# Down products of the fourth feed-forward layer in three fp32r passes, low halves of the weights on GpSimd

### What is the reference?

```python
def _L3_ffn_ref(hidden_states, w_gate, w_gate_up, w_down, w_sh_gate_up, w_sh_down):
    ...
    x = hidden_states.reshape(-1, orig_shape[-1])
    router_logits = x @ w_gate
    probs = jax.nn.softmax(router_logits, axis=-1)
    topk_w, topk_ids = jax.lax.top_k(probs, TOPK)
    topk_w = topk_w / jnp.sum(topk_w, axis=-1, keepdims=True)
    combine = jnp.sum(topk_w[..., None] * jax.nn.one_hot(topk_ids, E, dtype=x.dtype), axis=1)
    gu = jnp.einsum('th,ehf->etf', x, w_gate_up)
    act = _silu_and_mul(gu)
    eo = jnp.einsum('eti,eih->eth', act, w_down)
    routed = jnp.einsum('te,eth->th', combine, eo)
    shared = _silu_and_mul(x @ w_sh_gate_up) @ w_sh_down
    return (routed + shared).reshape(orig_shape)
    ...
    x = x + _L3_ffn_ref(_layernorm(x, axis=-1), L3_ffn_w_gate, L3_ffn_w_gate_up, L3_ffn_w_down, L3_ffn_w_sh_gate_up, L3_ffn_w_sh_down)
    return x
```

### What was edited?

The down products of the first three groups of the fourth layer (4, 4 and 3 chunks) are made in three fp32r passes: rounded hidden values times rounded weights, rounded hidden values times the rest of the weights, the rest of the hidden values times rounded weights. The last group (one chunk), and all other layers, stay in fp32.

ScalarE makes the rounded weights with a new copy of each group's down weights (128x1024, 128x1024, 128x768): two of them just before its part of the fourth layer, the third behind its `ht` copy of the first group. GpSimd, once the fourth layer's gates are there, subtracts to get the rests, into the place of the weights. ScalarE's copy out of PSUM now writes the rounded hidden values, and VectorE makes their rests with a new subtraction from PSUM for each group, after the gated product of the next group. A transpose that reuses the PSUM bank waits for that subtraction too. New tiles share addresses with older ones; none moves the work of other layers.

```diff
--- before.py
+++ after.py
@@ -140,6 +140,10 @@
 SPLIT_BLOCKS = [2 * n + 1 for n in range(1, len(FFN))]
 
 
+SPLIT_DOWN = [g for n in (3,) for g in range(BASE[n], BASE[n + 1] - 1)]
+DOWN_HIGHS = 3
+
+
 def program(nc, x_in, ident_in, coef_in, attn0_in, ctx_t, ctx_n, kv_in, rest_in, mask_in, b1_in, b2_in,
             gamma_in, beta_in, decay_in, headmask_in, w_in, out):
     with ExitStack() as ctx:
@@ -184,6 +188,8 @@
         cn = sb("cn", [P, B, D + 1])
         rest_w = sb("rest_w", [P, REST_W])
         g3 = sb("g3", [P, 2, P])
+        with nc.sbuf_tensor("down_low", [P, DOWN_SLOTS, DOWNW], F32R) as down_low:
+            pass
         down_ring = sb("down_ring", [P, DOWN_SLOTS, DOWNW])
         b2 = sb("b2", [FFN[0].experts + 1, D])
         gb = sb("gb", [P, 2 * D])
@@ -210,7 +216,7 @@
             pass
         v3 = sb("v3", [P, B, D])
         with nc.sbuf_tensor("wo_c", [P, K, D + 1], F32) as wo_c, nc.sbuf_tensor("shifted", [P, D + 1], F32) as shifted, \
-                nc.sbuf_tensor("wbet_t", [P, K, P], F32) as wbet_t:
+                nc.sbuf_tensor("down_high", [P, DOWN_HIGHS, DOWNW], F32R) as down_high:
             pass
         vo = sb("vo", [P, B, GROUPS1, 2 * G4])
         qsq, qn = sb("qsq", [P, D]), sb("qn", [P, D])
@@ -218,6 +224,8 @@
         minus_means, wo_means = sb("minus_means", [P, B]), sb("wo_means", [P, K])
         rms_eps, unused = sb("rms_eps", [P, 1]), sb("unused", [P, 1])
         with nc.sbuf_tensor("b1_row", [1, F0_HIDDEN], F32) as b1_row:
+            pass
+        with nc.sbuf_tensor("ht_l", [P, 2, MAXW], F32R) as ht_l, nc.sbuf_tensor("wbet_t", [P, K, P], F32) as wbet_t:
             pass
         rr = sb("rr", [P, K, 2, 4, P])
         with nc.sbuf_tensor("avn", [P, D], F32) as avn:
@@ -230,7 +238,10 @@
 
         qx = phase1.enter_context(nc.sbuf_tensor("qx", [P, K, B // 2, QUART, 2 * SQ], F32))
         phase1.close()
-        zb, ht = sb("zb", [P, 2, MAXW]), sb("ht", [P, 2, MAXW])
+        zb = sb("zb", [P, 2, MAXW])
+        with nc.sbuf_tensor("ht_h", [P, 2, MAXW], F32R) as ht_h:
+            pass
+        ht = sb("ht", [P, 2, MAXW])
         s_act, hid = sb("s_act", [P, 2, MAXW]), sb("hid", [P, 2, MAXW])
         wr, wgam, wbet, yn = sb("wr", [P, D]), sb("wgam", [P, D]), sb("wbet", [P, D]), sb("yn", [P, D])
         a_own = sb("a_own", [P, 2 * P])
@@ -281,6 +292,7 @@
         wup_hi, wup_lo, wup_rest = (sem(n) for n in ("wup_hi", "wup_lo", "wup_rest"))
         up_ps, z_ready, s_ready, h_ready, ht_ps, ht_ready, dn_ps = (sem(n) for n in (
             "up_ps", "z_ready", "s_ready", "h_ready", "ht_ps", "ht_ready", "dn_ps"))
+        down_hi, down_lo, ht_lo = (sem(n) for n in ("down_hi", "down_lo", "ht_lo"))
         wg_ps, wr_ready, wgb_ready, a_ps, a_ready, at_ps, ad_ready, o3_ps = (sem(n) for n in (
             "wg_ps", "wr_ready", "wgb_ready", "a_ps", "a_ready", "at_ps", "ad_ready", "o3_ps"))
         gn_ready, gnr_ready, y3_ready, y3t_ps = (sem(n) for n in ("gn_ready", "gnr_ready", "y3_ready", "y3t_ps"))
@@ -329,6 +341,10 @@
         def pool_lows(g):
 
             return len([i for i in range(SPLIT0, g + 1) if i in POOL_SPLIT])
+
+        def split_downs(g):
+
+            return len([i for i in SPLIT_DOWN if i <= g])
 
         def row_spans(group):
 
@@ -513,6 +529,12 @@
             pool.wait_ge(gn_ready, 1)
             pool.tensor_tensor(rstd[:, :], var_eps[:, :], mhalf[:, :], ALU.pow).then_inc(gnr_ready, 1)
             power(7)
+            pool.wait_ge(gate_ready, len(FFN))
+            for g in SPLIT_DOWN:
+                n = GROUPS[g].down_cols
+                pool.wait_ge(down_hi, split_downs(g))
+                pool.tensor_tensor(down_low[:, g % DOWN_SLOTS, 0:n], down_ring[:, g % DOWN_SLOTS, 0:n],
+                                   down_high[:, split_downs(g) % DOWN_HIGHS, 0:n].bitcast(F32), ALU.subtract).then_inc(down_lo, 1)
 
         @block_.tensor
         def _(pe):
@@ -688,6 +710,8 @@
                 pe.wait_ge(h_ready, g + 1)
                 if g >= 2:
                     pe.wait_ge(ht_ready, g - 1)
+                if g - 2 in SPLIT_DOWN:
+                    pe.wait_ge(ht_lo, split_downs(g - 2))
                 for a, size in GROUPS[g].chunks:
                     last = pe.transpose(ps[0:size, HT_BANK + g % 2, a:a + P], hid[:, g % 2, a:a + size], ident[:, :])
                 last.then_inc(ht_ps, 1)
@@ -695,6 +719,19 @@
             def down(g, first, last_group):
                 group, slot = GROUPS[g], g % DOWN_SLOTS
                 pe.wait_ge(ht_ready, g + 1)
+                if g in SPLIT_DOWN:
+                    pe.wait_ge(down_hi, split_downs(g))
+                    pe.wait_ge(down_lo, split_downs(g))
+                    high, low = down_high[:, split_downs(g) % DOWN_HIGHS, :], down_low[:, slot, :]
+                    parts = [(ht_h, high), (ht_h, low), (ht_l, high)]
+                    for p, (src, half) in enumerate(parts):
+                        if src is ht_l:
+                            pe.wait_ge(ht_lo, split_downs(g))
+                        for c, (a, size) in enumerate(group.chunks):
+                            last = pe.matmul(ps[:, Y_BANK, 0:D], src[0:size, g % 2, a:a + P], half[0:size, c * D:(c + 1) * D],
+                                             start=first and p == 0 and c == 0, stop=False)
+                    last.then_inc(dn_ps, 1)
+                    return
                 pe.wait_ge(down_loaded[slot], 16 * (g // DOWN_SLOTS + 1))
                 for c, (a, size) in enumerate(group.chunks):
                     last = pe.matmul(ps[:, Y_BANK, 0:D], ht[0:size, g % 2, a:a + P], down_ring[0:size, slot, c * D:(c + 1) * D],
@@ -963,6 +1000,14 @@
                     act.wait_ge(ksq_ready, len(TASKS))
                 for a, b in [halves_of(g)[p] for p in parts]:
                     copy(highs(g, a, b), weights(g, a, b)).then_inc(wup_hi, 1)
+
+            def high_down(g):
+                n = GROUPS[g].down_cols
+                act.wait_ge(down_loaded[g % DOWN_SLOTS], 16 * (g // DOWN_SLOTS + 1))
+                at = split_downs(g)
+                if at > DOWN_HIGHS:
+                    act.wait_ge(dn_ps, SPLIT_DOWN[at - 1 - DOWN_HIGHS] + 1)
+                copy(down_high[:, at % DOWN_HIGHS, 0:n], down_ring[:, g % DOWN_SLOTS, 0:n]).then_inc(down_hi, 1)
 
             def values3(w):
                 act.wait_ge(v3_ps, w + 1)
@@ -1017,9 +1062,12 @@
                         act.wait_ge(ht_ps, g + 1)
                         if g >= 2:
                             act.wait_ge(dn_ps, g - 1)
+                        dst = ht_h if g in SPLIT_DOWN else ht
                         for rows, c in row_spans(group):
-                            last = copy(ht[0:rows, g % 2, c], ps[0:rows, HT_BANK + g % 2, c])
+                            last = copy(dst[0:rows, g % 2, c], ps[0:rows, HT_BANK + g % 2, c])
                         last.then_inc(ht_ready, 1)
+                        if g + 2 in SPLIT_DOWN and n == 3:
+                            high_down(g + 2)
                     if n and i < count - 1 and g0 + i + 4 < len(GROUPS):
                         high_up(g0 + i + 4)
 
@@ -1116,6 +1164,8 @@
             copy(qt[:, 0, :], ps[:, TURN_BANKS[0], 0:P]).then_inc(y3t_ready[0], 1)
             act.wait_ge(shift_ps, 1)
             copy(shifted[:, :], ps[:, Y_BANK, 0:D + 1]).then_inc(shift_ready, 1)
+            for g in SPLIT_DOWN[:2]:
+                high_down(g)
             experts(3)
 
         @block_.vector
@@ -1286,6 +1336,13 @@
                     else:
                         last = dve.scalar_tensor_tensor(h, s, gates[:, e:e + 1], v, ALU.mult, ALU.mult)
                 last.then_inc(h_ready, 1)
+
+            def low_hidden(g):
+                dve.wait_ge(ht_ready, g + 1)
+                for rows, c in row_spans(GROUPS[g]):
+                    last = dve.tensor_tensor(ht_l[0:rows, g % 2, c], ps[0:rows, HT_BANK + g % 2, c], ht_h[0:rows, g % 2, c].bitcast(F32),
+                                             ALU.subtract)
+                last.then_inc(ht_lo, 1)
 
             def low_up(g, parts=(0, 1)):
                 for p in parts:
@@ -1347,6 +1404,8 @@
                 else:
                     for i in range(count):
                         hidden(n, g0 + i)
+                        if g0 + i - 1 in SPLIT_DOWN:
+                            low_hidden(g0 + i - 1)
                         if g0 + i + 3 < len(GROUPS):
                             low_up(g0 + i + 3, parts=[0] if i + 1 == count and n == 1 else (0, 1))
                 if n == 3:
```

### Where does the old version spend its time?

How to read it: one execution, slowest core, us unless ns; L and a number is a source line. 1 busy time by engine, 2 the same in 40 slices (tenths; PEclk the granted TensorE clock), 3 DMA queues, 4 the chain that set the end, 5 groups by cost and what they waited for, 6 DMA issues and landing times.

```text
span 162.7 us, 2926 instructions; the slowest of 8 cores (161.3 to 162.7 us)
## 1 busy us (share of the span) xinstructions
PE 154.5 (95%) x1056; PEld 123.2 (76%) x1056; DVE 108.2 (67%) x289; ACT 90.1 (55%) x168; POOL 25.9 (16%) x31
## 2 busy tenths in 40 slices
PE   7899979999989989999999999999999999999993
PEld 6664346678877879889966887888889976678991
DVE  3638964645769857749947699987558947465501
ACT  5216353388887866489593396755757424213420
POOL 2601304120149961000010100000000010110000
PEclk9999999999999999999999999999999999999999
DMA  5899999985996400069990079999998471000000
GB/s 58 254 288 342 312 291 336 314 326 174 262 295 191 157 0 4 0 185 296 290 273 26 0 203 305 293 309 327 333 314 308 132 206 52 6 0 0 0 0 32
DMA packets 9573, 30.48 MB, mean 187 GB/s; under 512 B 1484, under 2 KB 3543, under 8 KB 8024
## 3 DMA queue, kind: packets, MB, share of 16 engines
q1 hardware_dynamic: 9414, 30.30, 60.9%
q10 hardware_dynamic: 146, 0.01, 0.1%
HBM read 30.17 MB, written 0.13 MB: 186 GB/s over the span
## 4 chain that ended last, share of the span: by engine, by line
PE 75%; DVE 11%; DMA 5%; issue 3%; ACT 2%; SPq 1%; POOL 0%; DVEq 0%; ACTq 0%
PE ps L684 21%; PE ps L700 18%; PE ps L546 7%; DMA ct<-ctx_t 5%; PE ps L692 5%; PE ps L558 3%; PE ps L787 3%; PE ps L804 3%; PE ps L599 2%; PE ps L523 2%; PE ps L748 2%; PE ps L530 1%; DVE minus_means L1207 1%; PE ps L814 1%; DVE work L1199 1%
## 5 line engine op out<-in xcount | busy, mean ns | idle before, releaser
L700 PE MATMUL ps<-down_ring,ht 128*128 128x256 f32 (+1 forms) x138 | 32.8, 380 | 0.0
L913 ACT ACTIVATE high_ring<-up_ring 128x1024 fp32r<-128x1024 f32 (+5 forms) x36 | 30.1, 887 | 3.9 <-DMA up_ring<-w_in 3.8
L1294 DVE TENSOR_TENSOR low_ring<-up_ring,high_ring 128x1024 fp32r<-128x1024 f32 (+4 forms) x30 | 28.7, 995 | 0.0
L684 PE MATMUL ps<-high_ring,xt_h 128*128 128x512 f32 (+5 forms) x72 | 27.3, 385 | 0.0
L700 PEld LDWEIGHTS ps<-down_ring,ht 128*128 128x128 f32 (+1 forms) x138 | 24.7, 190 | 3.1 <-issue 0.3
L684 PE MATMUL ps<-low_ring,xt_h 128*128 128x512 f32 (+5 forms) x72 | 25.2, 356 | 0.0
L999 ACT ACTIVATE s_act<-ps,rstd 128x512 f32<-128x512 f32 (+5 forms) x18 | 10.9, 603 | 16.7 <-PE ps L684 16.5
L684 PE MATMUL ps<-high_ring,xt_l 128*128 128x512 f32 (+5 forms) x72 | 19.8, 356 | 0.0
L485 POOL TENSOR_TENSOR rstd<-var_eps,mhalf 128x1 f32<-128x1 f32 x8 | 4.7, 590 | 92.9 <-DVE var_eps L1157 82.1
L684 PEld LDWEIGHTS ps<-low_ring,xt_h 128*128 128x128 f32 x72 | 13.6, 189 | 1.7
L684 PEld LDWEIGHTS ps<-high_ring,xt_h 128*128 128x128 f32 x72 | 13.6, 189 | 1.7
(11 more groups left out here) (219 smaller groups left out, 232.3 us busy)
## 6 DMA issues: line engine op xcount, KB each, us to landing
up_ring<-w_in SPq DMA_DIRECT2D x11, 1024.0 KB, 9.3
down_ring<-w_in SPq DMA_DIRECT2D x12, 512.0 KB, 9.0
down_ring<-w_in SPq DMA_DIRECT2D x4, 384.0 KB, 7.1
up_ring<-w_in SPq DMA_DIRECT2D x2, 768.0 KB, 12.2
ct<-ctx_t SPq DMA_DIRECT2D x2, 512.0 KB, 8.2
cn<-ctx_n SPq DMA_DIRECT2D x1, 1024.0 KB, 11.5
up_ring<-w_in SPq DMA_DIRECT2D x2, 512.0 KB, 13.4
rest_w<-rest_in SPq DMA_DIRECT2D x1, 1024.0 KB, 16.3
```

What stands on the lines that cost most here:

```text
L684: last = pe.matmul(dst, src[:, k, :], half(g, a, a + group.width), start=p == 0, stop=p == len(parts) - 1)
L700: last = pe.matmul(ps[:, Y_BANK, 0:D], ht[0:size, g % 2, a:a + P], down_ring[0:size, slot, c * D:(c + 1) * D], start=first and c == 0, sto ...
L913: return act.activation(dst, src, ACT.Copy)
L1294: last = dve.tensor_tensor(low_halves(g, a, b), weights(g, a, b), highs(g, a, b).bitcast(F32), ALU.subtract)
```

### How long did it take before?

| | before |
|---|---|
| time, median of 3 runs | 165.05 us (164.26 to 185.53) |
| the profiled execution's own time | 164.53 us |
| its span on the slowest core | 162.7 us |
| TensorE matmul busy | 154.5 us, 95% |
| TensorE weight loads busy | 123.2 us, 76% |
| VectorE / ScalarE / GpSimd busy | 108.2 / 90.1 / 25.9 us |
| share of the chain that ended last | PE 75%, DVE 11%, DMA 5%, issue 3%, ACT 2% |
| all fp32 down products (line 700), matmuls | x138, 32.8 us |
| granted clock, 150 to 155 us | 1.00 |

### Did it help?

New time over old: 1.0077, so slower.

The changed kernel takes 165.99 us (165.76 to 166.71, 6 runs). The kernel before took 164.74 us in the middle of its five undisturbed runs beside it; a sixth took 185.53 us. The medians lie 1.25 us apart. The ratio is 1.0077, 95% interval 1.0049 to 1.0104: slower, by 0.8 to 1.7 us.

The account below looks back on a forecast made before the run. TensorE was taken to bound the fourth layer. Minus 0.7 us for cheaper products plus about 0.1 for ScalarE and waits made 0.6 us less than about 164.6: 164.0 us, between 163.1 and 165.3.

Parts of the forecast that it names:

- the sum: Whole kernel: minus 0.7 us saved, plus about 0.1 for ScalarE and extra waits, giving 0.6 us less.
- TensorE bounds the layer as long as nobody makes it wait: Fourth layer, from 144.4 us to the last addition: gapless TensorE matmuls set the time, so its savings shorten the layer.
- The saving of three passes: Fourth layer's down products: 0.36 to 0.42 us a chunk instead of 0.433, saving 0.7 us (0.15 to 0.8) for eleven.
- ScalarE's two copies fit ahead of the rounded tokens: Before the fourth layer: copies of 1.04 us each last until 143.65, rounded tokens due at 143.75, margin 0.1 us.
- GpSimd is done by 154 us and in time for each group: Fourth layer: subtractions start about 147.3, take 2.37, 2.37 and about 1.8 us; products need them at 153, 156, 158.
- VectorE's work falls into its idle time: Fourth layer: VectorE's new subtractions are hidden, the last ending near 157.4 us, just before the third group's last pass.
- The way to the other side that the prediction named: Fourth layer: copies delay rounded tokens by 0.5 us or more, GpSimd slows gated products; about 166 us. Slower: chance 0.02.

### Why was the prediction wrong?

The time came out 1.25 us higher (165.99 us against 164.74), where 0.6 us less had been forecast. The main cause is a contention that the sum had not priced: two subtractions of VectorE, 128x256 each with both inputs in SBUF, which made the low halves of the last group's up weights in 0.75 us, took 3.81 us beside GpSimd's new subtractions. They held back the second group's gated product, and TensorE waited 1.57 us for it on the slowest core and 1.6 us on every other. With GpSimd and ScalarE doing only the new side work, and TensorE the old fp32 products, the kernel took 166.35 us against 164.75 for the kernel before, and its fourth layer 1.77 us more. With the whole change in place and GpSimd merely started behind those two subtractions, it took 164.23 us.

Point by point:

- **TensorE bounds the layer as long as nobody makes it wait.** Right as said: the chain of waits of the kernel before has no gap in it, and once the contention is gone it has none again. In the changed kernel the condition did not hold.
- **The saving of three passes, 0.7 us (0.15 to 0.8) for eleven chunks.** The mechanism was right and the size too low; the measured saving lies just above the stated bounds. An fp32r product of 256 columns turned out at 0.118 us (twelve in 1.42 us), so a chunk at 0.354 against 0.433, and eleven save 0.88 us. The estimate, 0.12 to 0.14 us a product, was made between two neighbours in the trace, 128 columns at 0.108 and 384 at 0.175 us; the true value lies nearer to the lower one.
- **ScalarE's two copies fit ahead of the rounded tokens with 0.1 us to spare.** Right, with more to spare: they take 2.00 us, end at 143.75 in the changed kernel, and the rounded copy of the tokens starts at 144.06, 0.04 us after its transposes, as before.
- **GpSimd is done by 154 us and in time for each group.** Its own time was nearly right (6.90 us for the three, done at 154.6, against the forecast 6.5); no product waited for it.
- **VectorE's work falls into its idle time.** This is the step that failed. Only the new instructions of VectorE were placed in its idle time. The old ones that run beside GpSimd's new work were taken at their old durations, and two of them, due from 149.12 us, fell inside GpSimd's 147.70 to 154.60. The sum had 0.1 us for ScalarE and all extra waits together; the wait for the gated product and the slower transposes behind it (0.66 us for four instead of 0.44) cost 1.79.
- **The way to the other side that the prediction named**, at about 166 us, was that ScalarE's copies hold the rounded tokens back by half a microsecond or more, and that GpSimd slows VectorE's gated products. The copies held nothing back. The gated product came late, but none was slowed: the first took 0.75 us and the two instructions of the second 0.69 each, as before. What was blocked stood between them, and differs from them in that neither of its inputs comes from PSUM. So that 166 us agrees with the measured 165.99 is in good part luck.

The trace could have told this beforehand. In the second attention block of the kernel before, GpSimd makes six such subtractions of up to 2.37 us each, and every VectorE instruction beside them reads PSUM for one input; that stretch is no evidence that the two engines run freely side by side. One small sign was there: nine times GpSimd raises a 128x1 tile to a power, and it took 0.55 us seven times and 0.71 us the two times (at 91.0 and 144.8 us) when it began under a VectorE subtraction of 128x256 with both inputs in SBUF, which itself kept its 0.42 us. In the fourth layer the two 128x256 subtractions stand in VectorE's timeline right where GpSimd's new work would start.

The Trainium skill, page "SBUF — State Buffer", section "Who interferes with whom", states the rule: a VectorE instruction with two SBUF inputs contends with a GpSimd instruction that reads SBUF, the one that issues second "fully blocks" until the other is done, and with at most one SBUF input, outside the two-port modes, it does not contend. The traces agree in all three: of VectorE's two subtractions the second took 2.63 us where GpSimd's took 2.59; GpSimd's took 2.59 instead of 2.40 when it in turn came second; and the gated products of 512 columns and the subtractions from PSUM stayed at 0.68 to 0.75 us. Cutting GpSimd's instructions to 256 columns cut VectorE's delay from 3.06 to 1.08 us, which fits two waits of at most one 0.74 us piece each. That it is the place of the inputs, SBUF or PSUM, that decides was not tried by itself: no run moved an input of one of these instructions from one to the other.

About 0.3 us of the measured 1.25 remains beside the 0.91 us by which the fourth layer grew. The interval of the ratio (0.8 to 1.7 us) holds the 0.91 alone, and the typical core's span grew by about 0.8 us (163.08 us against 162.25 in a later series of runs of the kernel before), so it needs no cause in the change, though none was ruled out; the time at which a core reaches the second layer norm ranges from 23.4 to 24.7 us in the kernel before and from 23.9 to 25.0 in the changed one.

### What carries over to other kernels?

Before giving GpSimd work over SBUF, list what VectorE already does in that stretch, and look at each instruction's inputs: here those that take both from SBUF were held for up to one GpSimd instruction each, and those that take one from PSUM were not. If such an instruction stands ahead of something that TensorE waits for, start GpSimd behind it (one semaphore was worth 1.8 us here) or cut GpSimd's work into pieces shorter than the slack. Where only the slowest of many cores is timed, look at the middle core's span too for a gain below one per cent: with VectorE's subtractions moved ahead of the layer the slowest core's time stayed at 164.76 us, while the middle core's span shrank by 0.91 us.

### What did the runs show of the hardware?

- Both of VectorE's instructions paid: the first waited about 0.8 us for the rest of the GpSimd instruction that was running, the second 2.2 us for the whole of the next. Between GpSimd's back-to-back 2.4 us instructions there was room for just one 128x256 subtraction of VectorE (0.42 us). Two small instructions in a row cost two waits, 3.06 us in all.
- The contention works both ways, and each engine lost by the length of the other's instructions: VectorE lost 3.06 us to GpSimd, GpSimd 0.35 us to VectorE (6.90 us for its three against 6.55 undisturbed).
- An fp32r product with 256 columns costs 0.118 us and one with 128 columns 0.108, at a granted clock of 1.00. At 256 columns three passes (0.354 us a chunk) beat the fp32 product (0.433 us).
